# A state-space block with eight experts: start, end and last pass taken apart by group and tile, and the convolution's taps shared two and two

### What does this kernel compute?

```
xn = layernorm(x);  xi, z = split(xn @ in_proj)          # 512 + 512 channels
xc = silu(conv(xi, 4 taps, one filter per channel) + b)  # tap j reads token t-3+j
dt, B, C = split(xc @ x_proj)                            # 1 + 16 + 16
delta = softplus(dt * dt_w + dt_b)
h[n,t] = exp(delta * A[n]) * h[n,t-1] + delta * B[n,t] * xc[t]     # 16 states per channel
y = sum_n h[n,t] * C[n,t] + xc * D;   y = y * silu(z)
x1 = layernorm(2*x + y @ out_proj)
gates = softmax(x1 @ router); top 2 of 8 experts, 640 places each
out = layernorm(x1 + sum_e gate_e * (gelu(x1 @ w1_e + b1) @ w2_e + b2))
```

### What was edited?

- Start: the loads are in another order and have semaphores of their own, the input projection's weights are issued by ACT, the clearing of the table moves to step 20 of the first section; PE makes 40 transposes of the identity first. Group by group the first section's projection, convolution (two groups wholly on DVE), softplus, dx and u follow each other; the second section's norm stands ahead of it.
- Loop: products of 512 columns are cut in two. From the second section on PE makes two taps (`PT`), DVE adds two (`add_near_tap` in place in PSUM, then `add_tap`). dt goes through HBM and comes back on all partitions into `soft`; ACT makes the positive branch too (`soft_input`), so the product with ones and DVE's L1234 go. The ring of C rows has 2 places (was 4), that of products 6 (was 4). In the last section POOL makes no uT. `PLAN` is another table.
- End: the last back goes tile by tile through banks of its own; DVE makes the last two products; PE makes 130 transposes of the identity ahead of the experts; the first expert's rows come in two transfers on two queues.
- Last pass: the last expert's rows are not added to y_rows. All of y_rows is loaded, normalised and stored while that expert still runs; its own tokens' rows are gathered (`yg`), finished apart and scattered over the output.

```diff
-    "conv": [14, 15, 16, 17, 19, 19, 20, 21, 22, 23, 24, 25], "rt": [26],
+    "ygT": [10, 11, 12, 13], "conv": [13, 14, 15, 15, 17, 17, 19, 19, 20, 20, 21, 22, 23, 23, 23, 25], "rt": [26],
...
-RC = 4
-RB = 4
+RC = 6
+RB = 2
...
+def pool_makes(n):
+    return n % 2 == 1 and n // NST != LAST
...
+            def spread_dt(f):
+                sp.dma_start(dt_rows[f:f + 1, :], bt[0:1, :]).then_inc(dt_stored, 16)
+                store_c(f)
+                sp.wait_ge(dt_stored, 16 * f)
+                sp.dma_start(soft[:, DG - 1, 0:SEC], dt_rows[f, :].partition_broadcast(P)).then_inc(dt_in, 16)
...
-            pool.wait_ge(empty_made, 2)
-            pool.dma_start(slot_rows.rearrange("(t p) c -> p t c", p=P),
...
+                    if c == 0 and k == 20:
+                        clear_slots()
+                    if k % 2 and STEPS * c + k < ALL - 1:
                         make_ch(STEPS * c + k - 1)
...
+            def soft_input(f, g):
+                act.activation(delta[:, f % 2, g, :], dt_row(f), ACT.Identity, bias=dtb_sb[:, g:g + 1],
+                               scale=dtw_sb[:, g:g + 1]).then_inc(input_done, 1)
...
+            def keep_warm(bank, times):
+                for _ in range(times):
+                    pe.transpose(bank[:, 0:P], ident[:, :], ident[:, :])
...
+            def add_near_tap(f, g): 
+                wait_filled(dve, "conv", f, g)
+                dve.scalar_tensor_tensor(out=bank_of("conv", f, g), in0=xi[:, g, PT:PT + SEC],
+                                         scalar=cw_sb[:, g, PT:PT + 1], in1=bank_of("conv", f, g),
+                                         op0=ALU.mult, op1=ALU.add).then_inc(near_tap, 1)
...
+            def first_conv(n, g):
+                if n == 0:
+                    wait_emptied(dve, "xi", 0, g)
+                    dve.tensor_scalar(xc[:, g, :], xi[:, g, HALO:], cw_sb[:, g, HALO:TAPS], None, ALU.mult)\
+                        .then_inc(first_tap, 1)
+                    return
+                dve.wait_ge(halo_done, 1)
+                dve.wait_ge(first_tap, 2 * (n - 1) + g - 1)
+                dve.scalar_tensor_tensor(out=xc[:, g, :], in0=xi[:, g, n - 1:n - 1 + SEC], scalar=cw_sb[:, g, n - 1:n],
+                                         in1=xc[:, g, :], op0=ALU.mult, op1=ALU.add).then_inc(first_tap, 1)
...
+            def last_x1(i):
+                dve.wait_ge(last_rstd, i + 1)
+                if i == 0:
+                    dve.wait_ge(scattered, scattered_through(LAST - 1))
...
+            for k in (ALL - 2, ALL - 1):
+                dve.tensor_tensor(ch[:, j % RC, k % 2, :], h[:, k % RH, :], c_bc[:, (n // 2) % RB, n % 2, :], ALU.mult)\
...
-            sp.wait_ge(added, 16 * ST * EXPERTS + 16)
+            sp.wait_ge(added, 16 * ST * LATE + 16)
...
+            def late_stats(t):      
+                add_bias(LATE, t)
+                dve.wait_ge(yg_in, 16 * ST)
+                dve.scalar_tensor_tensor(out=yl[:, t, :], in0=eo[:, t, :], scalar=xg[:, LATE % 2, t, DIM:DIM + 1],
+                                         in1=yg[:, t, :], op0=ALU.mult, op1=ALU.add).then_inc(yl_done, 1)
...
+            pool.wait_ge(out_stored, 16 * (NT // FT))
+            late_rows(0)
+            late_rows(1)
+            late_rstd(4)
+            for t in range(2, ST):
+                late_rows(t)
```

More of the change, by code:

```diff
@@ L1 @@
+import itertools
 from contextlib import ExitStack
@@ L42 @@
 RH = 8
-RC = 4
-RB = 4
+RC = 6
+RB = 2
 LAG = 6
+HALF_SEC = SEC // 2
 LAST = NSEC - 1
+LATE = EXPERTS - 1
 PLAN = {
-    "xi": [0, 1, 2, 3, 3, 4, 5, 5], "skip": [6, 6, 7, 7], "x1T": [7, 11], "ygT": [12, 12, 13, 13],
-    "conv": [14, 15, 16, 17, 19, 19, 20, 21, 22, 23, 24, 25], "rt": [26],
[L53 to L61, removed]
@@ new lines @@
+    "rstd1": [19], "norm": [20, 21, 22, 24], "silu": [26], "gate_exps": [32], "take_xp": [40],
+    "abs": [46, 47, 47, 48], "soft": [47, 47, 47, 50], "take_xpT": [43], "rstd2": [39], "x1": [54, 54, 58, 58],
+    "take_dxT": [59, 59, 60, 60], "gate": [5, 6, 6, 6], "stats1": [11, 12, 12, 14],
+    "tap": [18, 18, 20, 20, 24, 24, 26, 26], "choose": [27, 28, 28, 29], "place": [33, 33],
+    "residual": [29, 31, 34, 36], "delta": [51, 51, 52, 53], "take_z": [47, 51, 53, 55], "shift1": [17],
+    "gate_inputs": [29], "gates": [34], "dispatch": [34, 36, 36, 40, 40, 43, 50, 50], "dx": [49, 50, 50, 52],
@@ L62 @@
+    "shift2": [50], "input": [46, 48, 48, 48],
 }
 LAST_PLAN = {
[L64 to L67, removed]
-    "choose": [18, 18, 18, 19], "place": [21, 21], "residual": [24, 25, 27, 32], "choose_b": [51, 52, 52, 53],
@@ new lines, in last_project, with last_x1_T @@
+            def last_project(i):
+                pe.wait_ge(last_ygT_taken, i + 1)
+                for g in range(DG):
+                    mm = pe.matmul(y_ps[i][:, 0:DIM], ygT[:, i, g * P:(g + 1) * P], out_sb[:, g, :],
+                                   start=(g == 0), stop=(g == DG - 1))
+                mm.then_inc(last_out, 1)
+            def last_x1_T(half):
+                pe.wait_ge(last_ygT_taken, QT)
+                for i in (2 * half, 2 * half + 1):
+                    pe.wait_ge(x1_done, QT * LAST + i + 1)
+                    for k in range(KD):
+                        first = k * HALF_SEC + (i % 2) * P
+                        mm = pe.transpose(u_ps[half][:, first:first + P], rows[:, i, 0, k * P:(k + 1) * P],
+                                          ident[:, :])
+                mm.then_inc(last_x1T, 1)
@@ new lines, in last_route @@
+            def last_route(half):
+                bank = bank_of("rt", LAST)
+                if half == 0:
+                    open_bank("rt", LAST)
+                pe.wait_ge(last_x1T_taken, half + 1)
+                for i in (2 * half, 2 * half + 1):
+                    for k in range(KD):
+                        mm = pe.matmul(bank[:, i * EXPERTS:(i + 1) * EXPERTS], x1T[:, k, tcol(i)], rw_sb[:, k, :],
+                                       start=(k == 0), stop=(k == KD - 1))
+                if half == 1:
+                    mm.then_inc(filled, 1)
```

640 lines of the change are left out of this document (425 added, 215 removed).

### Where does the old version spend its time?

One profiled execution on the slowest core, in us unless ns is written; L12 is line 12 of the kernel. 1 busy time (PEld: TensorE's weight loads), 2 busy tenths in 40 slices (PEclk: granted clock), 3 DMA queues, 4 the chain that ended last, 5 costly groups with the idle time before them and its releaser, 6 DMA issues. The chain is left out here.

```text
span 1383.4 us, 19205 instructions
## 1 busy us (share of the span) xinstructions
PE 1188.9 (86%) x6960; PEld 915.5 (66%) x6960; DVE 873.3 (63%) x1221; ACT 915.8 (66%) x1567; POOL 869.3 (63%) x554
## 2 busy tenths in 40 slices
PE   1778899989989988998998899788764999999990
PEld 0356677757757866775776687587652777777770
DVE  1358788788988889888788888998820111111114
ACT  1579889889979988898898898888621111111114
POOL 1148597677798889779878978989932222212123
PEclk9999899999999999999999999999976999999995
DMA  8100021002113110311301211132102322333318
GB/s 233 62 31 33 31 77 47 32 31 78 46 55 85 47 51 36 92 38 44 92 31 46 72 39 41 44 140 93 39 23 75 71 80 61 83 95 91 92 18 253
DMA packets 61278, 94.30 MB, mean 68 GB/s; under 512 B 9376, under 2 KB 48053, under 8 KB 61056
## 3 DMA queue, kind: packets, MB, share of 16 engines
q1 hardware_dynamic: 50912, 78.60, 17.4%
q0 software_dynamic: 10272, 14.47, 5.1%
HBM read 70.98 MB, written 27.63 MB: 71 GB/s over the span
## 5 line engine op out<-in xcount | busy, mean ns | idle before, releaser
L568 POOL TENSOR_TENSOR ch<-h,c_bc 128x1024 f32<-128x1024 f32 x256 | 606.7, 2382 | 121.8 <-DVE h L1214 115.5
L1214 DVE TENSOR_TENSOR_SCAN h<-decay,carry,banks 128x512 f32<-128x512 f32 x384 | 479.5, 1269 | 75.2 <-PE banks L942 58.3
L674 ACT ACTIVATE decay<-delta,nega 128x512 f32<-128x512 f32 x512 | 360.6, 714 | 65.4 <-DVE h L1214 62.2
L942 PEld LDWEIGHTS banks<-ident,uT 128*128 128x128 f32 x2048 | 245.3, 144 | 206.1 <-issue 121.3
L942 PE MATMUL banks<-ident,uT 128*128 128x128 f32 x2048 | 323.9, 283 | 50.4 <-DVE h L1214 24.1
L951 PE MATMUL banks<-ident,ch 128*128 128x128 f32 x2048 | 309.8, 277 | 5.2 <-POOL ch L568 5.1
L951 PEld LDWEIGHTS banks<-ident,ch 128*128 128x128 f32 x2048 | 245.4, 144 | 6.1 <-POOL ch L568 6.1
L655 POOL DMA_INDIRECT y_rows<-eo_w,gidx x40 | 61.8, 1544 | 240.8 <-DVE eo_w L1446 235.5
L919 ACT ACTIVATE hid<-banks,b_sb 128x640 f32<-128x640 f32 x64 | 50.8, 794 | 245.1 <-PE banks L1188 245.1
L1214 DVE TENSOR_TENSOR_SCAN h<-decay,banks 128x512 f32<-128x512 f32 x128 | 152.5, 1210 | 44.2 <-PE banks L942 37.8
L684 ACT ACTIVATE uT<-dxT_odd,bcT 128x512 f32<-128x512 f32 x224 | 152.9, 710 | 0.0
(11 more groups left out here) (140 smaller groups left out, 1343.1 us busy)
## 6 DMA issues: line engine op xcount, KB each, us to landing
c_bc<-c_rows SPq DMA_DIRECT2D x64, 512.0 KB, 3.7
w_even<-in_w_dram SPq DMA_DIRECT2D x8, 1024.0 KB, 9.1
w_odd<-in_w_dram SPq DMA_DIRECT2D x8, 1024.0 KB, 7.9
slot_rows<-rows POOLq DMA_DIRECT2D x1, 5160.0 KB, 25.9
xg<-slot_rows SPq DMA_DIRECT2D x8, 645.0 KB, 4.5
x_in<-in_x_dram SPq DMA_DIRECT2D x8, 512.0 KB, 6.5
xb<-in_x_dram SPq DMA_DIRECT2D x8, 512.0 KB, 7.9
y_rows<-rows SPq DMA_DIRECT2D x8, 512.0 KB, 6.5
```

The source lines that it names most:

```text
L568: pool.tensor_tensor(ch[:, j % RC, :, :], h[:, k % RH:k % RH + 2, :], c_bc[:, q % RB, n % 2:n % 2 + 1, :].to_broadcast([P, 2, SEC]), ALU.m ...
L674: act.activation(decay[:, k % RD, :], delta[:, c % 2, g, :], ACT.Exp, scale=nega[:, n % NST, g:g + 1]).then_inc(decay_done, 1)
L942: mm = pe.transpose(u_ps[k % 2][:, tcol(i)], uT[:, n % 2, i, g * P:(g + 1) * P], ident[:, :])
L1214: dve.tensor_tensor_scan(h[:, k % RH, :], decay[:, k % RD, :], u_ps[k % 2], start, ALU.mult, ALU.add).then_inc(scans, 1)
```

### How long did it take before?

| | us |
|---|---|
| median of 3 runs (1378.71 to 1382.34) | 1380.57 |
| the profiled execution's own time | 1385.24 |
| its span, first to last instruction | 1383.4 |
| first scan starts | 85.54 |
| last scan ends | 1004.8 |
| first expert's up projection starts | 1060.44 |
| last expert's down projection ends | 1351.5 |

### Did it help?

Change in run time: -6.2%.

The changed kernel takes 1295.81 us (median of four runs, 1294.35 to 1296.71) against 1380.66: a ratio of 0.9385, interval 0.9369 to 0.9401. That is faster, inside the range, and some 12 us above the forecast of 1284. The profiled execution took 1296.53, its span is 1294.8.

| stage | before | after | gain | forecast |
|---|---|---|---|---|
| launch to first scan | 85.5 | 49.5 | 36.0 | 38 |
| first scan to last scan's end | 919.3 | 899.0 | 20.3 | 25 |
| to the first product, and the clock in it | 55.6 | 43.7 | 12.0 + 1.8 | 14 |
| last down product to the end | 31.9 | 13.4 | 18.5 | 20 |

A forecast was written before the change was run, and what follows sets the result against it. It saw no single engine bounding the loop, PE bounding the experts, and waits at both ends. Gains of 38 (start), 25 (loop), 14 (behind it) and 20 (last pass) made 97: 1385.24 less 97, less 4.67, gives 1284 us; range 1256 to 1318.

The forecast's parts named there:

- (a): Start: ACT waits for the two norm loads alone, so projection starts near 12.7 instead of 31.05, gaining 18.35 us.
- (b): Start, projection to the x-projection's eviction: 17 us instead of 25.6, gaining 8.6, with DVE making two convolution groups alone.
- (c): Start, x-projection's eviction to first scan: a chain of 17.9 us instead of 28.9, gaining 11.
- two thirds of the 4.4 us that PE loses: Loop, middle sections: this share of PE's relief shortens DVE's waiting for PE, 3 us a section, 21 over seven.
- the best case: Loop: all of PE's 4.4 us and the wait for the dt bank are won, 7.5 a section.
- the worst: Loop: ACT paces every section, making each 3.1 us slower.
- rival B: Loop: ACT becomes the bound as softplus grows by 3.1 to 109.3 busy a section; 1305 to 1331 us, chance 0.22.
- The 40 to 42 us to the first product: Behind the loop: the predicted sign for the time from last scan to first product, that product's clock at 1.0.
- D: Ahead of the experts: transposes don't hold the clock, so 130 at half clock end 10 us late; 1296 us, chance 0.04.
- E: Loop: the ring of two C pairs stops POOL if landings exceed 14.8 us; slower, 1420 at 17 us landings, chance 0.03.
- C: Loop: PE was the only thing that mattered, so the loop gains 45 to 60; 1249 to 1264 us, chance 0.13.
- F: Start: some other load keeps it where it is and the rest cancels; 1380 us, chance 0.02.

### Why was the prediction right, and where not?

**Start (38, measured 36.0).** (a) gave 15.9 for 18.35: projection at 15.18, not 12.7. I took the end of the transposes, 12.5, from a trace in which x had the queue to itself, and left out that ACT evicts them first, 1.45. The weights "no longer wait their turn" was the wrong way to look at it: they were not what was late, and beside them x came later. (b) is 17.5 for 17: the projection took 8.73, at half clock to begin with, where I counted 7.0, and the rest was shorter than I had it. (c) is 16.8 for 17.9; its terms as I wrote them add up to 17.7.

**Loop (25, measured 20.3).** The size came near, the mechanism was wrong. The step that failed is "That waiting falls only where PE is late, in steps 13 to 35", of which I took "two thirds of the 4.4 us that PE loses". Those steps gained nothing, and three taps on PE run as fast. What I had kept for the best case, "the wait for the dt bank that goes with it", lies where the gain was: 8.3 a section in steps 40 to 48, of which 5.8 go with dt, softplus and their places in the table. What I had kept for the worst, ACT's burst, took 5.2 of them back; rival B was right of those 16 steps, and wrong of the section as a whole. That 8.3 less 5.2, less 0.7 in the first 40 steps, comes near the 3 of the forecast is luck. The busy times of a whole section (PE 105.1, ACT 107.7, DVE 101.2, POOL 98.0) came out within 2 of the forecast and did not show this; the cut at steps 40 and 48 does. What made the remaining 2.4 of the 8.3, which stay when dt goes back to its bank, was not tried. Last section: 98.4, for 97; in the profiles of the twelve experiments, which all leave it as it is, it takes 96.1 to 98.8.

**Behind the loop (14, measured 13.8).** The gate comes 2.2 behind the last scan (3 forecast), the logits 21.4 (21.5), and the clock gave its 1.8. The 40 to 42 us to the first product did not follow from my own terms: 55.6 - 9 - 1.3 - 2.2 is 43.1, and 43.7 it is.

**Last pass (20, measured 18.5).** The last store lands at 1282.57, 1.1 behind the last down product (1.6 forecast), and the first scatter, which waits for the stores, starts 0.85 after that. (Its row names DVE's lo, which ended at 1283.40; the first lo, all that this scatter needs, was long done.) The scatters take 8.8 to their landing for 10.1. The last of them is issued at 1289.76 and, landing in 2.4, done at 1292.2, but the span ends at 1294.8, while before it ended 0.4 behind the last landing: POOL's closing drain runs until 1294.57. The term that was mis-sized is what I put at nothing, the time behind the landing, 2.6.

**Rivals.** D: the transposes reach the full clock. E: a C pair lands in 3.7 as before, and POOL does not wait for one. C would have needed PE alone to matter. F is out.

### What carries over to other kernels?

Cut a loop's period at the places where the work changes before you ask which engine bounds it: means over the period hid a stretch where nothing could be won, one that gave 8 us and one that took 5 back. Moving work between two engines that wait for each other in turn brought nothing that could be told here; taking out a hand-over through a shared buffer, with new places in the table for what hung on it, and taking work from the engine that is full in one stretch, did. And carry a profiled execution's distance from the median over only as noise.

### What did the runs show of the hardware?

- A DVE pass from SBUF to SBUF that takes 0.51 alone took up to 5.4 beside POOL's products. The form that reads PSUM took 0.8, and the convolution's new tap, which works in place in PSUM, 0.730 on the mean, in a stretch in which POOL is busy for 57 of 73 us: PSUM is the safer place for DVE here.
- Of two large loads at launch on two queues the one needed first came late: x was taken up 2.65 later beside the weights than ahead of them, and the weights landed only 0.6 earlier (7.31 for 7.88).
- Transposes alone brought PE from half to full clock and held it for 11.6 us. Forty of them at the start did not help the changed kernel's projection: after an idle 1.94 us and the norm's eight transposes, the first of them one by one behind ACT, it began at half clock. With the weights behind x the norm's transposes followed the forty without a gap, and the projection ran at full clock. The changed kernel's window:

```profile
15.00:18.40 3.40, 3.22 (x8) 2.63 (x9) 0.39 (x2) 0.03 (x1) 0.00 (x0) 0.50 0.88 292
```
